# Hyperbolic sums of a decoder on eight cores: columns of one element read as tensors in place of scalars per partition

## The diff under test

Eight VectorE operations on 128x1 columns, run once for each slot, take their second or third column in another way. Five `tensor_scalar` operations with two columns as scalars per partition become `scalar_tensor_tensor` with one such scalar and the other column as a tensor. Three `tensor_scalar` operations with one column as the scalar become `tensor_tensor`. Arithmetic, order, waits and signals stay.

```diff
--- before.py
+++ after.py
@@ -795,11 +795,11 @@
 
                 def length_one():
                     dve.wait_ge(ev["otime"][s], nth(n, "otime"))
-                    dve.tensor_scalar(sm[s][:, 34:35], t1, w1_twice, one_w1w1, ALU.mult, ALU.add)\
+                    dve.scalar_tensor_tensor(sm[s][:, 34:35], t1, w1_twice, one_w1w1, ALU.mult, ALU.add)\
                         .then_inc(ev["inner"][s], 1)
-                    link(dve.tensor_scalar(c3, t1, t3, x13, ALU.mult, ALU.subtract))
+                    link(dve.scalar_tensor_tensor(c3, t1, t3, x13, ALU.mult, ALU.subtract))
                     dve.tensor_scalar(w1t1_one, t1, w1, 1.0, ALU.mult, ALU.add)
-                    link(dve.tensor_scalar(c3, c3, w1, t3, ALU.mult, ALU.add))
+                    link(dve.scalar_tensor_tensor(c3, c3, w1, t3, ALU.mult, ALU.add))
                     dve.tensor_scalar(c3, c3, 0.0, 2.0, ALU.max, ALU.mult)
                     link(dve.tensor_copy(oe[s][:, 0:2 * D].rearrange("p (j d) -> p j d", j=2)[:, :, 0], sm[s][:, 9:11]))
                     link(dve.scalar_tensor_tensor(z[s][:, :], oe[s][:, 0:D], w1, k32("origin"), ALU.mult, ALU.add))
@@ -812,17 +812,17 @@
                                              accum_out=sm[s][:, 8:9]).then_inc(ev["last_in"][s], 1)
                     link(cross(0, 2, 36))
                     cross(1, 2, 38)
-                    link(dve.tensor_scalar(w1x12, x12, w1, None, ALU.mult))
+                    link(dve.tensor_tensor(w1x12, x12, w1, ALU.mult))
 
                 def length_two():
                     dve.wait_ge(ev["rescale"][s], nth(n, "rescale", 0))
-                    dve.tensor_scalar(w2r1_twice, r1, w2_twice, None, ALU.mult)
+                    dve.tensor_tensor(w2r1_twice, r1, w2_twice, ALU.mult)
                     dve.wait_ge(ev["last_time"][s], nth(n, "last_time"))
-                    link(dve.tensor_scalar(c2, t2, w1t1_one, w1x12, ALU.mult, ALU.subtract))
+                    link(dve.scalar_tensor_tensor(c2, t2, w1t1_one, w1x12, ALU.mult, ALU.subtract))
                     link(dve.scalar_tensor_tensor(c2, c2, 0.0, w2r1_twice, ALU.max, ALU.mult))
-                    dve.tensor_scalar(sm[s][:, 35:36], c2, one_w2w2, None, ALU.add).then_inc(ev["inner"][s], 1)
+                    dve.tensor_tensor(sm[s][:, 35:36], c2, one_w2w2, ALU.add).then_inc(ev["inner"][s], 1)
                     dve.tensor_copy(oe[s][:, 2 * D:2 * D + 1], t2).then_inc(ev["placed"][s], 1)
-                    link(dve.tensor_scalar(p23, t2, t3, x23, ALU.mult, ALU.subtract))
+                    link(dve.scalar_tensor_tensor(p23, t2, t3, x23, ALU.mult, ALU.subtract))
                     link(dve.scalar_tensor_tensor(p23, p23, 0.0, w2_twice, ALU.max, ALU.mult))
                     link(dve.scalar_tensor_tensor(half_sum, r1, c3, p23, ALU.mult, ALU.add))
```

## What the kernel has to compute

```python
def _lresnet(x, y, w):
    z = x + w * y
    inner = -z[..., :1] ** 2 + jnp.sum(z[..., 1:] ** 2, -1, keepdims=True)
    return jnp.sqrt(C) * z / jnp.sqrt(jnp.clip(-inner, EPS))
...
def step(y, packed):
    W1, b1, W3, b3, W2, b2, wt, hit = packed
    out = _lmlp(xt, W1, b1, W3, b3, W2, b2)
    z = _lresnet(y, out, wt[:, None])
    return (jnp.where(hit[:, None], z, y), None)
y, _ = jax.lax.scan(step, y0, (We1, be1, We3, be3, We2, be2, w_te.T, hit_te.T))
z = _lmlp(xt, Ws1, bs1, Ws3, bs3, Ws2, bs2)
out = _lresnet(y, z, 1.0)
```

## The kernel as it stood

| | |
|---|---|
| time, median of 3 runs | 137.1 us (137.08 to 137.13) |
| span of the profiled execution, slowest core (7) | 136.1 us |
| spans of the 8 cores | 132.9 to 136.1 us |
| granted TensorE clock, mean of each core | 0.991 to 0.996 |
| TensorE busy | 117.7 us (86%) |
| VectorE busy | 93.6 us (69%), 317 instructions |
| ScalarE busy | 73.8 us (54%) |
| GpSimd busy | 26.9 us (20%) |
| chain that ended last, by engine | PE 39%, DVE 30%, ACT 17%, issue 8% |

### Profiler output for the unedited kernel

One profiled execution on the slowest core, in us unless ns is written; L12 is line 12 of the kernel. 1 busy time (PEld: TensorE's weight loads), 2 busy tenths in 40 slices (PEclk: granted clock), 3 DMA queues, 4 the chain that ended last, 5 costly groups with the idle time before them and its releaser, 6 DMA issues.

```text
span 136.1 us, 2838 instructions; the slowest of 8 cores (132.9 to 136.1 us)
## 1 busy us (share of the span) xinstructions
PE 117.7 (86%) x1063; PEld 88.3 (65%) x1063; DVE 93.6 (69%) x317; ACT 73.8 (54%) x232; POOL 26.9 (20%) x53
## 2 busy tenths in 40 slices
PE   6699889997998999998958789989899879899970
PEld 2183456855685689897935426566797677799860
DVE  3642997479953475999899999894378957363522
ACT  3030579436993699836045408475489999514110
POOL 3308200110000200003645354201102021110101
PEclk9999999999999999999999999999999999999998
DMA  4999999920000000000000000000000000000000
GB/s 103 203 268 278 360 259 367 278 62 0 2 0 5 0 0 0 0 5 0 0 2 0 0 5 0 0 0 0 5 0 2 0 5 0 2 7 0 5 15 19
DMA packets 2702, 7.68 MB, mean 56 GB/s; under 512 B 432, under 2 KB 1696, under 8 KB 2336
## 3 DMA queue, kind: packets, MB, share of 16 engines
q1 hardware_dynamic: 2688, 7.50, 19.5%
HBM read 7.03 MB, written 0.13 MB: 53 GB/s over the span
## 4 chain that ended last, share of the span: by engine, by line
PE 39%; DVE 30%; ACT 17%; issue 8%; DMA 2%; POOL 2%; POOLq 0%; DVEq 0%
ACT big L455 6%; DVE big L656 5%; DVE top L655 4%; PE banks L1015 3%; DVE big L730 3%; PE banks L1005 3%; PE banks L1158 3%; PE banks L1199 3%; PE banks L1036 3%; PE banks L1228 3%; DMA first<-x_dram 2%; PE banks L1192 2%; PE banks L977 2%; ACT big L427 2%; PE banks L1163 2%
## 5 line engine op out<-in xcount | busy, mean ns | idle before, releaser
L319 POOL TENSOR_TENSOR rstd<-variance,powers 128x1 f32<-128x1 f32 x14 | 7.8, 555 | 66.2 <-DVE variance L616 64.6
L427 ACT ACTIVATE big<-banks 128x512 f32<-128x512 f32 (+1 forms) x24 | 13.5, 599 | 2.8 <-PE banks L1015 2.6
L1015 PE MATMUL banks<-first,big 128*128 128x128 f32 (+1 forms) x96 | 13.8, 279 | 1.1 <-ACT big L420 0.7
L655 DVE TENSOR_REDUCE top<-banks 128x4 f32<-128x512 f32 (+1 forms) x18 | 12.1, 671 | 3.2 <-PE banks L1005 3.2
L1015 PEld LDWEIGHTS banks<-first,big 128*128 128x128 f32 (+1 forms) x96 | 10.5, 140 | 5.2 <-ACT big L420 2.0
L656 DVE TENSOR_TENSOR big<-banks,top 128x512 f32<-128x512 f32 (+1 forms) x18 | 12.2, 680 | 0.6
L455 ACT ACTIVATE big<-banks,top 128x120 f32<-128x120 f32 x32 | 11.5, 470 | 0.0
L455 ACT ACTIVATION_READ_ACCUMULATOR big<-banks,top 128x1 f32 x32 | 9.6, 317 | 0.0
L420 ACT ACTIVATE big<-banks,top 128x128 f32<-128x128 f32 (+1 forms) x24 | 6.8, 370 | 4.9 <-DVE top L653 4.9
L1106 PEld LDWEIGHTS banks<-xT,weights 128*128 128x128 f32 x64 | 8.4, 192 | 0.6 <-issue 0.3
L1228 PE MATMUL banks<-big,weights 128*128 128x128 f32 x64 | 8.4, 280 | 0.2 <-DVE big L879 0.2
(11 more groups left out here) (226 smaller groups left out, 277.5 us busy)
## 6 DMA issues: line engine op xcount, KB each, us to landing
weights<-weights_dram SPq DMA_DIRECT2D x1, 1801.0 KB, 13.7
weights<-weights_dram SPq DMA_DIRECT2D x1, 1410.0 KB, 21.6
weights<-weights_dram SPq DMA_DIRECT2D x2, 512.0 KB, 16.2
weights<-weights_dram SPq DMA_DIRECT2D x1, 768.0 KB, 10.1
weights<-weights_dram SPq DMA_DIRECT2D x1, 449.5 KB, 6.4
row_parts<-dense_part_ SPq DMA_DIRECT2D x3, 112.2 KB, 15.6
weights<-weights_dram SPq DMA_DIRECT2D x1, 259.0 KB, 14.3
weights<-weights_dram SPq DMA_DIRECT2D x1, 256.0 KB, 3.1
```

What stands on the lines that cost most here:

```text
L319: pool.tensor_tensor(rstd[s][:, :], var[s][:, :], minus_half, ALU.pow).then_inc(ev[f"rstd{k}"][s], 1)
L427: act.activation(probs[s][0:keys, 4 * T * g:4 * T * g + 4 * T], b[s][g][0:keys, :], ACT.Exp, scale=scale)\
L655: link(dve.tensor_reduce(largest, sc, AX.X, ALU.max))
L1015: last = pe.transpose(b[s][g][0:keys, T * j:T * j + T], shifted[s][:, at:at + keys], ident)
```

## On the chip

Run time stayed within half a per cent, down by 0.49%.

| | before | with the change |
|---|---|---|
| time, median of 22 runs each | 137.12 us | 136.35 us |
| ratio, 95% interval | | 0.9951 [0.9935, 0.9967] |
| spans of the 8 cores, profiled execution | 132.9 to 136.1 us | 132.0 to 134.5 us |
| granted TensorE clock, mean of each core | 0.991 to 0.996 | 0.993 to 0.997 |

The kernel became faster, by 0.49% or 0.67 us; the interval reaches from 0.45 to 0.89 us. The ratio is formed from the fast runs, without one slow run of the kernel before at 149.56 us, and it isn't the quotient of the two medians, which differ by 0.77 us.

What follows compares the result with a forecast made beforehand. VectorE was taken to set the pace where the change acts (busy 12.74 of 14.10 us). Saving 0.39 us a slot, 0.78 us for both, 0.5 to 0.75 us at the scores, 0.6 us finally: 136.5 us, range 136.1 to 137.0 us.

Steps and rivals of the forecast that it cites:

- The price of a scalar: VectorE column operations: time follows scalars fetched per partition, 264 ns with two, 214 or 220 with one, 158 with none.
- The term for the five: Five two-scalar VectorE operations per slot: each goes from 264 to 220 ns, 0.22 us for a slot.
- The path: Slot 0's next attention starts from normalised x, 0.52 us earlier; VectorE takes up its scores behind all sixteen, 0.5 to 0.75 us.
- What is lost on the way: Behind slot 0's scores, both slots in fixed orders: shift passes nearly whole, some loss at waits, 0.6 us left.
- The other side: GpSimd's powers and TensorE's order release next work, or TensorE's clock drops: 137.1 us or slightly more; within 0.2% 0.18, slower 0.05.

## Afterwards

### Why the prediction was right, and which step of it was not

**The main cause.** Each scalar per partition that a VectorE operation on a 128x1 column fetches costs 50 to 60 ns here, in both forms that take one (`tensor_scalar` and `scalar_tensor_tensor`), and a second column read as a tensor costs next to nothing (159 ns for a three-operand form with a tensor and a constant, 153 ns for `tensor_scalar` with two constants). The change takes one fetch out of each of eight operations in each of two slots, sixteen in all. VectorE does them on the path that sets the end, and from the first of them to its last operation in the kernel the changed kernel takes 0.86 us less (68.63 to 67.77 us, median of eight cores). With six constants per slot turned into such scalars, and the new forms kept, 0.76 us came back and the time was that of before (ratio 1.0003 [0.998, 1.0026]).

**The time and its direction: right.** Forecast were 136.5 us and faster; measured were 136.35 us and a ratio of 0.9951 [0.9935, 0.9967], 0.67 us less.

**The price of a scalar: right in kind, a little small.** The prediction read it from unchanged neighbours: 264 ns with two scalars, 214 to 220 with one, 158 with none. The two-scalar operations went to 208 to 214 ns and the others to 154 to 160 ns, 51 to 57 ns less for each of the eight. The term for the five was mis-sized: it set 44 ns for each, from an unchanged three-operand operation (L827) at 220 ns, and with these five changed alone the stretch fell by 0.52 us, 52 ns for each of ten operations. For the six operations that became `tensor_tensor`, 56 ns were forecast, by way of a three-operand form, and changing them alone gave 53 ns; the trace before had a nearer row, a `tensor_tensor` on such columns (L700) at 158 ns. VectorE was to save 0.78 us and saved 0.86 us. A better measure was at hand in the timeline before: what counts is the distance from one start to the next, and that was 0.30 us behind a two-scalar operation that is waited for (L800) and 0.24 to 0.25 us behind a one-scalar one (L815, L827), so 0.05 to 0.06 us.

The Trainium skill, page "VectorE: DVE Perf Modes", section "The TRN2 errata — SBUF-src ops pay a fixed extra latency per instruction", gives (N+151)/0.96 ns for an fp32 `tensor_tensor`, which it measured at N of 512 and 2048. Worked out from that figure for N = 1, an estimate is 158 ns. The trace agrees: 154, 159 and 160 ns for the three.

**The path: this step failed.** The prediction let the next attention of slot 0 start from its normalised x, with only slot 0's eight operations and three of slot 1's ahead of it, so that 0.52 us would pass, and, as VectorE comes to the first reduction on the scores behind all sixteen, at most 0.75 us there. The normalised x did start only 0.58 us earlier, but that reduction started 0.86 us earlier, by the full saving of all sixteen operations. VectorE reaches it in its own fixed order: the reduction starts 0.07 us behind the start of the VectorE operation ahead of it, in both kernels, while the scores had ended 0.17 us before it (0.11 us with the change). The scores themselves ended 0.81 us earlier, as x was not what came last for them either. That was `k_by_head`, which is made from x too, but to which VectorE comes only behind all sixteen. In the kernel before it ends at 78.25 us; it reads a PSUM bank that TensorE then overwrites with the last of its score masks, and that mask starts at 78.31 us, right ahead of the scores. With the five operations of slot 1 behind the normalised x put back to their old form, that x started as early as with the whole change, yet the scores ended 0.23 us later, the reduction started 0.28 us later and the end came 0.29 us later. The prediction had followed what the scores are computed from, and neither which of their waits ended last nor that VectorE itself came to the reduction later than the scores did.

**What is lost on the way: overrated.** "Some loss at waits" was forecast. There is none that can be seen: 0.86 us at the first reduction on the scores, 0.85 at the wide attention's first exponential, 0.86 at the end. The likely reason, which no run tests, is that behind the change nothing is tied to a moment from outside: in both traces no computing engine waits for a transfer behind 65 us, no data goes between the cores, and a fixed order with all engines shifted alike stays as it was.

**The other side didn't come.** The prediction's strongest doubt was that GpSimd's powers and TensorE's order, not VectorE, release the next work, or that a longer gap lowers TensorE's clock. One power of GpSimd does stand on the path: VectorE's last fold of slot 1 (L839) starts 0.1 us after that power ends, in both kernels. But VectorE sets this power off itself, behind all sixteen operations, so that it came earlier with them. The wait of 0.32 us for GpSimd ahead of the first L798 lies before the change and is the same in both. The granted clock is 1.00 in this stretch in both. TensorE's order has taken a little: the scores moved by 0.81 us while `k_by_head` moved by 0.85 us; as the reduction didn't wait for them, nothing of that reached the end.

**Why the time says 0.67 and the stretch 0.86 us.** The time's interval, 0.45 to 0.89 us, holds both, and the runs can't tell whether they differ. The time also holds what comes before the stretch, and that scatters far more than the effect: the first L798 came at 62.3 to 65.5 us on the eight cores of one execution. The slowest core's span fell by 1.6 us (136.1 to 134.5), and 0.83 us of it come from there (65.51 and 64.68 us on the two slowest cores); it isn't the gain. The forecast was 0.6 us less. That the time's 0.67 us stands so near to it is partly luck: the saving was set too small (0.78 for 0.86 us) and so was the share of it that reaches the end (0.6 us for nearly all), and the time's interval is too wide to show either.

### What to carry to other kernels

In a chain of VectorE operations on columns of one element, count the scalars fetched per partition: use the form that reads a column as a tensor wherever there is only one element, and keep constants as constants. Then find the chain's next consumer by what its start follows in the timeline, not by what it computes with: here the first reduction on TensorE's scores followed VectorE's own operation ahead of it by 0.07 us, the scores having ended before, and every small operation ahead of it in VectorE's order counted, of the other slot too. To judge half a per cent, align the traces at the first operation concerned and compare from there on all cores.

### What the runs showed of the hardware beyond what I had expected

- The saving in the distance from start to start is as large as in the duration itself. Behind L798, for which VectorE doesn't wait, the next operation started 0.19 us later before and 0.14 us later with the change, though durations overlap there (0.27 and 0.22 us).
- A column of another tile in the place of a constant took somewhat more than one of the same tile: 63 ns in the stretch for each of twelve, beside 52 and 53 ns for those taken away. Which part of that is the tile wasn't measured.
- One execution repeats itself on all eight cores within 0.05 us over 68 us in the kernel before and with the change (within 0.12 us in the four others), while the moment at which that stretch begins differs by 3.2 us and 2.5 us.
